# Hybrid retention, gated MLP and selective scan layer: every engine's order written out for all eight chunks, carried state moved to GpSimd

## The edit

The step functions and their loops are replaced by lists that name every call with its chunk. The lists of the opening, the middle steps and the end differ from one another. VectorE takes the first norm's statistics ahead of all weight work, and the splitting of later weights and the shifting of the quantised weights stand between calls of the first chunk. TensorE reads the flag after two steps instead of three. `dve_carry`, two fused VectorE operations per block, becomes `pool_carry`, a product and a sum on GpSimd with a semaphore between them. Keys and values of the first chunk wait for the low weights themselves, since they no longer always follow the queries. What is computed is the same.

```diff
-        outer_made, outer_masked, state_ready, states_read = (
-            sem("outer_made"), sem("outer_masked"), sem("state_ready"), sem("states_read"))
+        outer_made, outer_masked, state_decayed, state_ready, states_read = (
+            sem("outer_made"), sem("outer_masked"), sem("state_decayed"), sem("state_ready"), sem("states_read"))
...
         def pe_keys(pe, c):
             pe.wait_ge(n1.done["lo"], c + 1)
+            if c == 0:
+                pe.wait_ge(weight_lo, 2)
             pe_features(c, 1, 2, k_turned)
...
         def pe_keys_values(pe, c, tt):
             if tt == 0:
                 pe.wait_ge(n1.done["lo"], c + 1)
+                if c == 0:
+                    pe.wait_ge(weight_lo, 2)
             else:
...
-        def dve_carry(dve, c, t):
-
-            dve.wait_ge(outer_masked, c + 1)
-            if t == TT - 1:
-                dve.wait_ge(states_read, c + 1)
-                dve.wait_ge(state_ready, TT * c + t)
-            else:
-                after(dve, state_ready, TT * c)
-            for f in range(FT):
-                last = nc.vector.scalar_tensor_tensor(retain[:, (t + 1) % TT, f, :], retain[:, t, f, :],
-                                                      const("chunkdecay")[:, f:f + 1], kvmask[:, t, f, :],
-                                                      ALU.mult, ALU.add)
-            last.then_inc(state_ready, 1)
...
+        @per_chunk
+        def pool_carry(pool, c, t):
+
+            pool.wait_ge(outer_masked, c + 1)
+            if t == TT - 1:
+                pool.wait_ge(states_read, c + 1)
+                pool.wait_ge(state_ready, TT * c + t)
+            else:
+                after(pool, state_ready, TT * c)
+            g = TT * c + t
+            new = retain[:, (t + 1) % TT]
+            nc.gpsimd.tensor_tensor(new, retain[:, t], const("chunkdecay").unsqueeze(2).to_broadcast([P, FT, P]),
+                                    ALU.mult).then_inc(state_decayed, 1)
+            pool.wait_ge(state_decayed, g + 1)
+            nc.gpsimd.tensor_tensor(new, new, kvmask[:, t], ALU.add).then_inc(state_ready, 1)
 
...
+        def pe_opening(pe, low):
+            pe_norm_turn(pe, 0, n1)
+            pe_queries(pe, 0)
+            pe_keys(pe, 0)
+            pe_keys_values(pe, 0, 0)
+            pe_keys_values(pe, 0, 1)
+            pe_gates(pe, 0)
+            pe_outer(pe, 0)
+            pe_scores(pe, 0, 0, 0)
+            pe_scores(pe, 0, 0, 1)
+            pe_states(pe, 0)
+            pe_values(pe, 0, 0)
+            pe_scores(pe, 0, 1, 0)
+            pe_scores(pe, 0, 1, 1)
+            pe_values(pe, 0, 1)
+            pe_group_var(pe, 0)
+            pe_project(pe, 0)
+            pe_norm_turn(pe, 0, n2)
+            pe_norm_turn(pe, 1, n1)
+            pe_gate_up(pe, 0, f1, 0, True)
...
+        def pe_rest(pe, low):
+            pe_norm_turn(pe, 2, n1)
+            pe_gate_up(pe, 1, f1, 0, True)
+            pe_steps_size(pe, 0)
+            pe_gate_up(pe, 1, f1, 1, True)
+            pe_queries(pe, 2)
+            pe_keys_values(pe, 2, 0)
+            pe_gate_up(pe, 1, f1, 2, True)
...
+        def act_all(act):
+            act_weights(act, 0)
+            act_norm_apply(act, 0, n1)
+            act_weights(act, 1)
+            act_weights(act, 2)
+            act_norm_turn(act, 0, n1)
+            act_norm_round(act, 0, n1)
+            act_weights(act, 3)
+            act_queries(act, 0)
+            act_norm_twice(act, 0)
+            act_keys(act, 0)
+            act_weights(act, 4)
+            act_keys_values(act, 0, 0)
+            act_weights(act, 5)
+            act_keys_values(act, 0, 1)
...
+        def dve_all(dve):
+            dve_norm_stats(dve, 0, n1)
+            dve_prepare(dve, 0)
+            dve_prepare(dve, 1)
+            dve_clear(dve)
+            dve_weights(dve, 0)
+            dve_weights(dve, 1)
+            dve_prepare(dve, 5)
+            dve_queries_decay(dve, 0)
+            dve_keys(dve, 0)
+            dve_queries(dve, 0)
+            dve_down(dve)
+            dve_keys_values(dve, 0, 0)
+            dve_keys_values(dve, 0, 1)
+            dve_gates(dve, 0)
+            dve_outer(dve, 0)
+            dve_weights(dve, 2)
+            dve_score(dve, 0, 0)
+            dve_score(dve, 0, 1)
+            dve_score(dve, 0, 2)
+            dve_score(dve, 0, 3)
+            dve_weights(dve, 3)
+            dve_score(dve, 0, 4)
+            dve_score(dve, 0, 5)
+            dve_prepare(dve, 6)
+            dve_score(dve, 0, 6)
+            dve_score(dve, 0, 7)
+            dve_norm_stats(dve, 1, n1)
+            dve_weights(dve, 4)
+            dve_norm_stats(dve, 2, n1)
+            dve_weights(dve, 5)
+            dve_group_gate(dve, 0)
+            dve_group_scale(dve, 0)
+            dve_ret_split(dve, 0)
+            dve_project(dve, 0)
...
+        def pool_all(pool):
+            pool_norm_stats(pool, 0, n1)
+            pool_norm_split(pool, 0, n1)
+            pool_down(pool)
+            pool_carry(pool, 0, 0)
+            pool_norm_stats(pool, 1, n1)
+            pool_norm_stats(pool, 0, n2)
+            pool_norm_split(pool, 0, n2)
+            pool_norm_split(pool, 1, n1)
+            pool_wide_spread(pool)
+            pool_carry(pool, 0, 1)
+            pool_residual(pool, 0)
+            pool_norm_stats(pool, 0, n3)
+            pool_carry(pool, 1, 0)
...
             @block.tensor
             def _(pe):
                 pe.wait_ge(small_loaded, 48)
-                for i in range(3):
-                    pe_step(pe, i, True)
+                pe_opening(pe, True)
                 pe.wait_ge(wide_known, 1)
                 wide = pe.value_load(wide_flag[0:1, 0:1], min_val=0, max_val=1)
                 with pe.If(wide > 0):
-                    for i in range(3, CHUNKS + 3):
-                        pe_step(pe, i, True)
+                    pe_rest(pe, True)
                 with pe.Else():
-                    for i in range(3, CHUNKS + 3):
-                        pe_step(pe, i, False)
+                    pe_rest(pe, False)
 
             @block.scalar
             def _(act):
-                act_first(act)
-                for i in range(CHUNKS + 3):
-                    act_step(act, i)
+                act_all(act)
 
             @block.vector
             def _(dve):
-                dve_first(dve)
-                for i in range(CHUNKS + 5):
-                    dve_step(dve, i)
+                dve_all(dve)
 
             @block.gpsimd
             def _(pool):
-                for i in range(CHUNKS + 3):
-                    pool_step(pool, i)
+                pool_all(pool)
```

More of the change, by code:

```diff
@@ L1112, in act_first @@
-        def act_first(act):
+        def pe_opening(pe, low):
[18 more added lines that the diff above has]
+            pe_gate_up(pe, 0, f1, 0, True)
+            pe_gate_up(pe, 0, f1, 1, True)
+            pe_gate_up(pe, 0, f1, 2, True)
+            pe_keys(pe, 1)
+            pe_queries(pe, 1)
+            pe_keys_values(pe, 1, 0)
+            pe_gate_up(pe, 0, f1, 3, True)
+            pe_down(pe, 0, f1, 0)
+            pe_gate_up(pe, 0, f1, 4, True)
+            pe_down(pe, 0, f1, 1)
+            pe_gate_up(pe, 0, f1, 5, True)
+            pe_down(pe, 0, f1, 2)
+            pe_down(pe, 0, f1, 3)
+            pe_keys_values(pe, 1, 1)
+            pe_down(pe, 0, f1, 4)
+            pe_down(pe, 0, f1, 5)
+            pe_gates(pe, 1)
+            pe_outer(pe, 1)
+            pe_scores(pe, 1, 0, 0)
+            pe_norm_turn(pe, 0, n3)
+            pe_scores(pe, 1, 0, 1)
+            pe_states(pe, 1)
+            pe_gate_up(pe, 0, f2, 0, low)
+            pe_gate_up(pe, 0, f2, 1, low)
+            pe_scores(pe, 1, 1, 0)
+            pe_values(pe, 1, 0)
+            pe_gate_up(pe, 0, f2, 2, low)
+            pe_gate_up(pe, 0, f2, 3, low)
+            pe_scores(pe, 1, 1, 1)
+            pe_gate_up(pe, 0, f2, 4, low)
+            pe_values(pe, 1, 1)
+            pe_down(pe, 0, f2, 0)
+            pe_gate_up(pe, 0, f2, 5, low)
+            pe_group_var(pe, 1)
+            pe_down(pe, 0, f2, 1)
+            pe_down(pe, 0, f2, 2)
+            pe_down(pe, 0, f2, 3)
+            pe_down(pe, 0, f2, 4)
+            pe_down(pe, 0, f2, 5)
+            pe_project(pe, 1)
+            pe_norm_turn(pe, 0, n4)
+            pe_norm_turn(pe, 1, n2)
+            pe_state_inputs(pe, 0)
@@ L1191, in dve_first @@
-        def dve_first(dve):
+            act_norm_turn(act, 0, n1)
[8 more added lines that the diff above has]
+            act_keys_values(act, 0, 1)
+            act_gates(act, 0)
+            act_group_norm(act, 0)
+            act_weights(act, 6)
+            act_group_root(act, 0)
@@ new lines, in dve_all @@
+            dve_score(dve, 2, 1)
+            dve_scan(dve, 0, 7)
+            dve_score(dve, 2, 2)
+            dve_outer(dve, 2)
+            dve_norm_split(dve, 1, n3)
+            dve_score(dve, 2, 3)
+            dve_scan(dve, 0, 8)
+            dve_scan(dve, 0, 9)
```

(200 more changed lines are left out.)

2075 lines of the change are left out of this document (1766 added, 309 removed).

## What the kernel has to compute

```python
x = x + attn(_layernorm(x))      # retention with 16 heads of 16, then a SiLU-gated MLP with hidden width 682
x = x + ffn(_layernorm(x))       # quantised gated MLP, hidden width 704
x = x + scan(_layernorm(x))      # selective scan, 16 states per feature
x = x + ffn(_layernorm(x))       # the same quantised MLP again

# attn
h = _layernorm(x, norm1_w, norm1_b)
q, k, v = split(h @ wq), split(h @ wk) * DH ** (-0.5), split(h @ wv)
scores = jnp.einsum('bhsd,bhtd->bhst', q, k) * Dm[None]          # Dm[h,s,t] = gamma_h ** (s - t) for s >= t, else 0
ret = norm_over_head(jnp.einsum('bhst,bhtd->bhsd', scores, v))
x = x + jax.nn.silu(h @ wg) * ret @ wo
h2 = _layernorm(x, norm2_w, norm2_b)
x + jax.nn.silu(h2 @ w1) * (h2 @ w2) @ w3
# ffn
W = (wq.astype(jnp.float32) - 128.0) * scale[:, None]
down(jax.nn.silu(gate(x)) * up(x))
# scan, one step per token
h = dA_t * h + dBu_t
y_t = jnp.einsum('bdn,bn->bd', h, C_t)
```

## Where the time went without the edit

| what | before |
|---|---|
| median of 3 runs | 704.22 us (704.14 to 708.88) |
| the profiled execution: time, span | 706.26 us, 703.8 us |
| TensorE matmul busy | 584.3 us, 83% of the span, x4384 |
| VectorE (DVE) busy | 533.6 us, 76% |
| GpSimd (POOL) busy | 411.1 us, 58% |
| ScalarE (ACT) busy | 378.2 us, 54% |
| chain that ended last | PE 61%, DVE 13%, ACT 8%, POOL 8%, issue 5% |
| scan's two GpSimd products, L978 and L990 | x64 each, 2378 and 2377 ns |
| low part of the second q, k, v, gate weight piece (DVE L671) | starts 15.45 us, takes 1.22 us |
| down weights of the quantised MLP issued (L1008) | 15.30 us |
| `xr` out: first and last store issued | 260.8 and 701.2 us |

### Profiler output for the unedited kernel

How to read it: one execution, slowest core, us unless ns; L and a number is a source line. 1 busy time by engine, 2 the same in 40 slices (tenths; PEclk the granted TensorE clock), 3 DMA queues, 4 the chain that set the end, 5 groups by cost and what they waited for, 6 DMA issues and landing times.

```text
span 703.8 us, 11941 instructions
## 1 busy us (share of the span) xinstructions
PE 584.3 (83%) x4384; PEld 525.3 (75%) x4384; DVE 533.6 (76%) x1065; ACT 378.2 (54%) x747; POOL 411.1 (58%) x358
## 2 busy tenths in 40 slices
PE   0474799796989997999799989998999888945637
PEld 0453789696969986998699879987998786944526
DVE  3664665389869996999699969996899679856733
ACT  3422524564567546864776468546854665445411
POOL 0300201366767776777677767776777569848940
PEclk9975799797999999999999999999999999986958
DMA  8600000041003211421132112211320132212300
GB/s 315 216 1 0 1 1 1 13 128 72 31 5 116 65 58 34 107 76 53 40 97 86 44 48 93 90 32 45 94 89 32 47 93 89 76 55 97 83 22 15
DMA packets 26923, 46.83 MB, mean 67 GB/s; under 512 B 2800, under 2 KB 9456, under 8 KB 26736
## 3 DMA queue, kind: packets, MB, share of 16 engines
q1 hardware_dynamic: 26864, 46.05, 20.3%
HBM read 43.68 MB, written 2.36 MB: 65 GB/s over the span
## 4 chain that ended last, share of the span: by engine, by line
PE 61%; DVE 13%; ACT 8%; POOL 8%; issue 5%; DMA 3%; SPq 2%; POOLq 0%; DVEq 0%; ACTq 0%
PE bank L302 30%; PE bank L354 14%; PE bank L506 5%; PE bank L417 4%; POOL hbuf L990 3%; PE bank L444 3%; POOL hbuf L978 3%; DVE n_stats L716 2%; DVE hbuf L922 2%; PE bank L320 2%; DMA dn_int<-w_dn_dram 2%; ACT gated L744 2%; SPq L1003 2%; ACT bank L646 1%; POOL n_rstd L951 1%
## 5 line engine op out<-in xcount | busy, mean ns | idle before, releaser
L922 DVE TENSOR_TENSOR_SCAN hbuf<-bank,hstate,hbuf 128x256 f32<-128x256 f32 x256 | 177.5, 734 | 42.2 <-ACT bank L646 41.0
L978 POOL TENSOR_TENSOR hbuf<-du,b_rep 128x1024 f32<-128x1024 f32 x64 | 151.8, 2378 | 46.1 <-PE bank L506 40.5
L646 ACT ACTIVATE bank<-delta,a_neg 128x256 f32<-128x256 f32 x256 | 111.6, 469 | 87.8 <-DVE hbuf L922 87.8
L990 POOL TENSOR_TENSOR hbuf<-hbuf,c_rep 128x1024 f32<-128x1024 f32 x64 | 152.1, 2377 | 5.2
L302 PE MATMUL bank<-in_f_hi,gu_hi 128*128 128x256 f32 x384 | 108.5, 310 | 6.4 <-DVE hid L774 4.8
L951 POOL TENSOR_TENSOR n_rstd<-n_var,cst 128x2 f32<-128x2 f32 (+1 forms) x40 | 31.1, 778 | 129.5 <-DVE n_var L721 91.2
L302 PE MATMUL bank<-in_f_lo,gu_hi 128*128 128x256 f32 x384 | 98.7, 285 | 0.0
L354 PE MATMUL bank<-dn_int,hid 128*128 128x256 f32 x384 | 89.6, 381 | 0.7 <-issue 0.7
L506 PE MATMUL bank<-cst,hbuf 128*128 128x128 f32 x512 | 75.5, 297 | 10.9 <-POOL hbuf L990 10.9
L564 ACT ACTIVATE hid<-bank,gate_half 128x256 f32<-128x256 f32 x96 | 45.2, 471 | 73.1 <-PE bank L302 71.3
L302 PEld LDWEIGHTS bank<-in_f_hi,gu_hi 128*128 128x128 f32 x384 | 74.2, 193 | 13.7 <-DVE hid L774 7.2
(11 more groups left out here) (155 smaller groups left out, 1305.8 us busy)
## 6 DMA issues: line engine op xcount, KB each, us to landing
c_rep<-bc_dram SPq DMA_DIRECT2D x64, 256.0 KB, 3.6
b_rep<-bc_dram SPq DMA_DIRECT2D x64, 256.0 KB, 3.4
xr<-x_dram SPq DMA_DIRECT2D x8, 256.0 KB, 5.8
out_dram<-xr SPq DMA_DIRECT2D x8, 256.0 KB, 2.2
raw_w<-w_dram SPq DMA_DIRECT2D x2, 768.0 KB, 11.9
raw_gu<-w_gu_dram SPq DMA_DIRECT2D x2, 768.0 KB, 12.8
raw_qkvg<-w_qkvg_dram SPq DMA_DIRECT2D x2, 512.0 KB, 7.7
cst<-consts_dram SPq DMA_DIRECT2D x1, 1024.0 KB, 10.1
```

The costliest lines, as they stand in the source:

```text
L646: nc.scalar.activation(banks[6][:, ft * T:(ft + 1) * T], delta[:, c % 2, ft, :], ACT.Exp, scale=a_neg[:, k:k + 1]).then_inc(decay_made, 1)
L922: nc.vector.tensor_tensor_scan(h, banks[6][:, ft * T:(ft + 1) * T], h, hstate[:, n, ft:ft + 1], ALU.mult, ALU.add).then_inc(scanned, 1)
L978: nc.gpsimd.tensor_tensor(hbuf[:, g % 3], du[:].unsqueeze(1).to_broadcast([P, 2, FT, T]), b_rep[:, g % RING].unsqueeze(2).to_broadcast([P, ...
L990: nc.gpsimd.tensor_tensor(h, h, c_rep[:, g % RING].unsqueeze(2).to_broadcast([P, 2, FT, T]), ALU.mult).then_inc(outs_made, 1)
```

## Timing with the edit

Run time went up by 1.4%.

| | before | after |
|---|---|---|
| median | 705.38 us (4 runs) | 714.81 us (713.59 to 718.16, 4 runs) |
| the profiled execution: time, span | 706.26, 703.8 us | 714.32, 712.5 us |
| ratio after / before | | 1.0139 (95% interval 1.0107 to 1.0171) |

The account below looks back on a forecast made before the run. The prediction took TensorE to bound the middle, with larger room in the opening and just before the end. Opening 7 and 3, middle 6, end 4: 704.2 - 7 - 3 - 6 - 4 = 684 us, range 669 to 699.

Parts of the forecast that it names:

- The early start: Opening: with the first norm's statistics first, the second low weight becomes the limit and products start some 10 us sooner.
- 7 us until the first MLP and 3 more up to the steady middle: Opening: of products starting some 10 us sooner, 7 us count until the first MLP, 3 more up to the middle.
- VectorE's displaced splits: Opening: weight splits still owed stand inside chunk 0's chain; in the opposite case they take back the opening's gain.
- A fitted order can win perhaps a third of each 4 us gap: Middle: reordering wins perhaps a third of TensorE's 4 us gap per step, 6 us over five steps.
- The end: Before the end: TensorE's gaps give 2 to 3 us, mixing last down products among last gates about 1.5; 4 summed.
- VectorE loses 11 us: Carry: VectorE loses 32 operations of 347 ns, 11 us in all, but off the limiting engine.
- the strongest way to the other side: Carry queues behind GpSimd scan products, delaying 2 to 3 us per chunk; middle, opening gain nothing: about 714 us; slower 0.07.

## Review

### Why the prediction was wrong

The forecast was 684 us, from 704.2: 10 us won in the opening, 6 in the middle, 4 at the end. Measured were 714.8. The main cause of the slowdown is the place of one GpSimd call, the all-reduce that gives every partition the flag on the low parts of the quantised weights. The list of after puts it ahead of the second carry and of the residual of chunk 0; with it moved to where nothing waits for it (and with it VectorE's copy of the flag, 0.14 us) the kernel took 704.9 us, 9.9 less, which is the whole distance to before. What kept it from going below before are the lists behind the opening, worth another 6.3 us.

- **The early start: right in size, not in its limit.** The forecast had the first products some 10 us sooner, with the norm's statistics ahead of the weight splits, and the second low weight as the new limit. They came at 18.18 instead of 27.79 us, and the second norm of chunk 0 was still 10.4 us ahead (60.9 against 71.3). The low weight was done at 16.02 us; the products waited for the norm's own chain, whose last link, GpSimd's low part of the normed input, ran from 16.87 to 18.13 us. That both lie close together was luck.
- **"7 us until the first MLP and 3 more up to the steady middle": the step that failed.** The forecast kept 10 us of the opening. It costed VectorE's displaced splits and never asked what stood ahead of the residual in GpSimd's list. The all-reduce is recorded with 0.38 us, but GpSimd started nothing for 7.20 us behind it (84.97 to 92.55 us in after). Through the residual and the end of the first MLP, VectorE's gates of chunk 1 came 7.2 us late for TensorE, and the granted clock over 80 to 120 us was 0.87 where before had 0.96 and 1.00. At the norm of chunk 2 nothing was left: 134.2 against 133.9 us. Moved by three calls only, behind the residual but still ahead of the first carry of chunk 1, the all-reduce made TensorE wait 10.8 us for that carry and the kernel took 716.8 us; behind that carry it was off the path, and the granted clock over 80 to 120 us was 1.00. The splits, which the forecast feared, weren't the limit: with the all-reduce clear the norm of chunk 2 started at 125.0 us, 8.9 sooner than in before. Ahead of the lists of before, the opening so cleared was worth 6.5 us in the whole kernel (698.6 us), not 10.
- **"A fitted order can win perhaps a third of each 4 us gap", 6 us in all: wrong in sign.** Each step of before was already 71.1 us with 67 to 68 us of TensorE busy. The written-out lists made the four steps from chunk 3 to chunk 7 72.7, 71.9, 75.8 and 72.6 us. With the opening of after kept clear and the lists of before behind it the kernel took 698.6 us, against 704.9 with those of after, which have the carry on GpSimd: 6.3 us for the middle and end lists. With the all-reduce clear, putting the DMA queue's list in the order in which GpSimd frees the buffers gave 3.9 of them (701.0 us). In after the queue issues up to six loads of b before the next load of c, and GpSimd waited 15.3 us in the middle for loads, where before had no such wait. The other 2.4 us (1.0 by the ratios to before, so hardly clear of the noise) are left to the engines' own lists: in the traces these take 5.5 us more from chunk 3 to chunk 7 and 4.9 us less behind it. Which calls cost the 5.5 was not isolated.
- **The end: its gain was hidden.** 4 us were forecast; from the norm of chunk 7 to the last instruction it is 210.3 us after and 210.5 before. GpSimd waited 11.1 us for loads there; with only the DMA queue's order put right the stretch took 207.9 us, 2.6 less than in before.
- **"VectorE loses 11 us": mis-sized.** That took the median of 347 ns. The 32 carries held VectorE for 29.8 us, a mean of 971 ns, because those that start beside a GpSimd product last until it ends: in one pair the first took 1.64 us, to 168.61, and the second 2.43 us, to 170.96, where products ended at 168.46 and 170.82 us. TensorE waited 1.5 us for that pair. So the carry on GpSimd was no neutral part of the change and not, as the strongest way to the other side had it, its danger: before with the carry alone on GpSimd took 696.9 us against 705.6, and after with the carry back on VectorE took 721.4 against 714.8 (where the place it was put back to may have its share). Of the 8.7 us some belong to GpSimd's scaling of the down weights, which that run also put off: the low part of a weight, 5.04 us beside the scaling, took 1.75. A further run that was to split the two moved the carry behind a scan product as well, stretched every step to 72.4 us, and took 710.5 us. By its trace the scaling is worth 3.6 us at the norm of chunk 1. The step of chunk 2 exceeded the other steps by 3.6 us in before and by 0.4 us in that run, so about 3 us are the carry's; how the rest divides stays open.
- **That danger does exist in another place.** In that same run the carry stood one scan product (2.39 us) later in GpSimd's list, and TensorE waited about 1.05 us in each step for it. In after it doesn't: TensorE has no wait for `retain` worth a line.

The Trainium skill, "SBUF — State Buffer", section "SBUF: two separate sides", says that VectorE and GpSimd share one port pair under an exclusive lock: of a GpSimd operation that reads SBUF and a VectorE operation with two SBUF inputs, the one that starts first has the pair for the whole instruction and the other is blocked. The traces agree: the low part of a weight and the carry, both with two SBUF inputs, were held until the GpSimd operation ended (the low part took 5.04 us beside it, 1.75 without), while `kvmask`, which is read from a bank, took its usual 0.68 us in the middle of a product, at 166.26 us, right ahead of the two carries that were held. The Trainium skill, "GPSIMD Engine Reference", section "2.1 Instruction dispatch", says that the first call of a freshly loaded function on GpSimd pays about 6 us of loading that no instruction of the profile shows. The traces come near that figure: 5.5 to 5.8 us in which GpSimd starts nothing stand ahead of the all-reduce in the five runs where its input was there already. Behind it 6.94 to 7.20 us more pass before the next ordinary operation (three traces). What GpSimd does in either gap no trace shows.

### What to carry to other kernels

A static list per engine is only as good as the costs it was laid out with: look in the trace for the gap behind each rare operation, not at its own record, and place it where its engine would wait anyway. Check a DMA queue's list against the order in which the consumer frees the buffers, since one load too early in line holds all behind it. Before pricing a VectorE operation by its median, compare median and mean: where two SBUF inputs meet a busy GpSimd they part (347 and 971 ns here), and moving such an operation, or the GpSimd one beside it, can be worth more than its length.

### What the runs showed that was not expected

- The all-reduce of a 128x1 tile, 0.38 us by its record, costs GpSimd 5.5 to 5.8 us ahead and 6.94 to 7.20 us behind. The part ahead shows only where the input was there already: in after GpSimd waited 15.31 us for the input and started the all-reduce at once.
- One place in GpSimd's list, the carry behind instead of ahead of a 2.4 us product, is worth 1.3 us in every 71.1 us step.
- Clearing a 7.2 us wait of TensorE brought the norm of chunk 2 9.2 us forward (134.2 to 125.0), with the granted clock at 1.00 instead of 0.87 from 80 to 120 us. At the norm of chunk 3 7.4 of them were left; the medians lie 9.9 us apart, the two traced executions 7.0.
- The carry left one step 4.1 us shorter though TensorE had waited 1.5 us for it: TensorE's busy time in that step fell by 3.0 us, at a granted clock of 0.93 instead of 0.87.
